# Memory layer: the second chunk's lower-order corrections go through ScalarE, a step is reordered, and two layer openings are rearranged

**Profiler page.** The page is one execution under the profiler, slowest core; times in us unless marked ns, Lnnn a source line. Parts: engine busy times, 40 slices in busy tenths (PEclk is TensorE's granted clock), DMA queues, the critical chain, the costliest instruction groups (busy, mean ns, idle before and its releaser), DMA issues. The chain is left out here.

```text
span 2037.7 us, 63138 instructions
## 1 busy us (share of the span) xinstructions
PE 1698.4 (83%) x26252; PEld 1008.9 (50%) x26252; DVE 1494.3 (73%) x2794; ACT 1013.2 (50%) x1745; POOL 878.7 (43%) x875
## 2 busy tenths in 40 slices
PE   6999999997389579898898889888873895898976
PEld 2222222222278246776677667767652782333432
DVE  4888888882756388888888878888727562678874
ACT  3787877775111354545454444445431123656653
POOL 2455444530635175656566555566505351112110
PEclk8899999999599779999999999999996896999988
DMA  6930000002122100000000000000021221000000
GB/s 253 417 133 1 2 1 1 2 1 94 42 60 65 47 7 19 19 20 10 21 21 15 19 19 19 9 19 19 19 100 39 61 66 47 1 0 11 5 11 16
DMA packets 55429, 88.19 MB, mean 43 GB/s; under 512 B 10112, under 2 KB 42240, under 8 KB 54784
## 3 DMA queue, kind: packets, MB, share of 16 engines
q1 hardware_dynamic: 50048, 73.90, 10.4%
q0 software_dynamic: 5120, 10.53, 1.6%
HBM read 27.47 MB, written 46.43 MB: 36 GB/s over the span
## 5 line engine op out<-in xcount | busy, mean ns | idle before, releaser
L1095 DVE TENSOR_REDUCE work<-psum 128x1 f32<-128x512 f32 x512 | 325.7, 685 | 67.1 <-PE psum L933 54.6
L1026 ACT ACTIVATE work<-psum 128x512 f32<-128x512 f32 x512 | 277.8, 597 | 91.1 <-PE psum L944 78.9
L933 PE MATMUL psum<-work 32*128 32x512 bf16 x1024 | 197.5, 396 | 13.1 <-POOL work L875 6.0
L944 PE MATMUL psum<-work 32*128 32x512 bf16 x1024 | 199.6, 384 | 9.4 <-ACT work L1026 9.4
L1678 POOL TENSOR_TENSOR work<-work,w 128x512 f32<-128x512 f32 x128 | 139.5, 1090 | 126.7 <-DVE work L1764 125.1
L1688 POOL TENSOR_TENSOR work<-work 64x512 f32<-64x512 f32 x128 | 162.4, 1269 | 24.7 <-PE psum L1351 16.9
L1329 PE MATMUL psum<-xn,w 128*128 128x256 f32 x512 | 145.4, 409 | 30.3 <-DVE work L1770 20.7
L1566 ACT ACTIVATE work<-psum 128x512 f32<-128x512 f32 x128 | 76.4, 597 | 177.5 <-PE psum L1329 176.6
L2183 POOL DMA_INDIRECT moe_out<-work x96 | 98.2, 1023 | 117.8 <-DVE work L2398 98.0
L956 PE MATMUL psum<-work 128*32 128x512 f32 x1024 | 137.2, 608 | 4.9 <-ACT work L1026 4.9
L933 PEld LDWEIGHTS psum<-work 32*128 32x128 bf16 x1024 | 45.0, 92 | 191.7 <-DVE work L1095 115.1
(11 more groups left out here) (332 smaller groups left out, 3867.6 us busy)
## 6 DMA issues: line engine op xcount, KB each, us to landing
moe_in<-sq SPq DMA_DIRECT2D x64, 512.0 KB, 6.4
sq<-work SPq DMA_DIRECT2D x320, 32.0 KB
work<-expert_w SPq DMA_DIRECT2D x2, 4624.0 KB, 14.7
work<-moe_in SPq DMA_DIRECT2D x52, 129.0 KB, 2.2
rs<-moe_out SPq DMA_DIRECT2D x16, 256.0 KB, 4.3
w<-weights SPq DMA_DIRECT2D x1, 3440.0 KB, 14.1
x<-x_in SPq DMA_DIRECT2D x4, 512.0 KB, 6.3
out<-x SPq DMA_DIRECT2D x8, 256.0 KB, 2.0
```

What stands on the lines that cost most here:

```text
L933: mm = pe.matmul(bank_of("max", n), qop[rows(r), Q % QBUF, part, qt * P:(qt + 1) * P], kop[rows(r), Q // KV % 2, part, :], start=part == 0 ...
L944: mm = pe.matmul(bank_of("exp", n), kop[rows(r), Q // KV % 2, part, kt * P:(kt + 1) * P], qop[rows(r), Q % QBUF, part, :], start=part == 0 ...
L1026: act.activation(E[:, kt % 2, r, :], bank_of("exp", n), ACT.Exp).then_inc(exped, 1)
L1095: dve.tensor_reduce(mx[:, Q % 2, qt, r:r + 1], bank_of("max", n), AX.X, ALU.max).then_inc(maxed, 1)
```

**Starting point.**

| | us |
|---|---|
| median of 3 runs | 2048.98 (2044.7 to 2053.01) |
| profiled execution's own time | 2039.6 |
| its span in the profile | 2037.7 |
| mean granted TensorE clock | 0.934 of full speed |

**Task.**

```python
# memory layer; 16 heads of 64, segments of 32 tokens
xn = (x - mu) / jnp.sqrt(var + 1e-05) * ln_g + ln_b
q, k, v = jnp.split(xn @ w_qkv, 3, axis=-1)
def step(carry, inp):                     # one segment
    mem, z = carry
    scores = jnp.where(mask, einsum(q_s, k_s) * SCALE, -jnp.inf)      # q_s, k_s after rope
    sdpa = einsum(softmax(scores), v_s)
    sq, sk = elu1(qn_s), elu1(kn_s)
    mem_out = einsum(sq, mem) / (einsum(sq, z)[..., None] + 1e-06)
    out = beta * mem_out + (1.0 - beta) * sdpa
    prev_v = einsum(sk, mem) / einsum(sk, z)[..., None]
    mem = mem + einsum(sk, v_s - prev_v)
    z = z + sk.sum(axis=2)
    return (mem, z), out
```

**Patch.** It has three parts. (1) In the memory layer, the second segment's half of a second chunk is copied to dch by ScalarE, as the first chunk's already was. (2) The steady step has a new order on TensorE, ScalarE and VectorE. (3) In the memory layer the normalisation goes in pairs (b, b + 4), so that the first pair holds all that units 0 to 3 read, with other banks; its last parts are interleaved with the first projections, and four of the scalings by ln_g and ln_b come later. In the attention layer, TensorE and GpSimd start the first scores after fewer waits, and the dequantisation of the tail's weights runs at the end of the score loop.

```diff
 # attention layer
-        pool.wait_ge(zeroed, ONE + 6)
+        pool.wait_ge(zeroed, ONE + 5)
-        norm_pe(pe, s, done, first_operands, first_kept, arrive=...)     # ended with a wait for all of normed
-        s.rest_there(pe)
-        pe.wait_ge(zeroed, ONE + 6)
+        norm_pe(pe, s, done, first_operands, first_kept, arrive=..., keep=2)   # waits for all but the last pair
+        pe.wait_ge(s.logged, ONE + done // 2 + PAIRS)
-        pe.wait_ge(s.normed, ONE + done + B)
         for i in range(STEPS):
+            if i == 1:
+                pe.wait_ge(s.normed, ONE + done + B)
+                s.rest_there(pe)
+                pe.wait_ge(zeroed, ONE + 6)
...
-            if i == 4:
+            if i == MAXIMA:
                 s.dequantise(dve)
 # memory layer, DMA queue: one segment's half for each chunk
-                for i in range(1 + c):
-                    sp.wait_ge(d_ready, cnt(u, 4, 2 * c + i + 1))
+                sp.wait_ge(d_ready, cnt(u, 4, 2 * c + 1))
 # PE, opening: norm() now holds the turns, centres, variances and the first two projections
+            centers(3)
+            variances(2)
+            pe.wait_ge(affine, ONE + 2)
+            project(0, 0)
+            pe.wait_ge(s.logged, ONE + first_pair + 3)
+            variances(3)
+            project(0, 1)
...
 # PE, step
             values(u + 1, 2)
+            values(u + 1, 3)
             inner_keys(u, 1)
-            if u + 2 < UNITS:
-                project(u + 2, 0)
-            values(u + 1, 3)
             recall_queries(u, 1, (masked, cnt(u + 1, 2, 1)))
-            inner_queries(u, 1)
             if u + 2 < UNITS:
+                inner_queries(u, 1, lambda: project(u + 2, 0))
                 project(u + 2, 1)
 # ACT, step
+            softmax_exp(u, 1)
             grams_kept(u, 0)
             grams_kept(u, 1)
             exponent(u + 1, 2)
             values_kept(u + 1, 0)
-            softmax_exp(u, 1)
...
             keys_kept(u, 1, 1)
+            second_half_placed(u, 0, (0,))
             exponent(u + 1, 4)
-            second_half_placed(u)
+            second_half_placed(u, 0, (1,))
...
             values_kept(u + 1, 2)
+            values_kept(u + 1, 3)
+            softmax_exp(u + 1, 0)
+            if chunk(u, 1) < LAST:
+                second_half_placed(u, 1)
             if u + 2 < UNITS:
                 exponent(u + 2, 0)
-            values_kept(u + 1, 3)
-            softmax_exp(u + 1, 0)
 # DVE: opening, then step
+            scale_pair(2)
+            scale_pair(3)
             density_math(0)
...
+            row_weights(u, 0)
             if u:
                 add_out(u - 1)
-            row_weights(u, 0)
             take_projection(u + 1, 1)
             sum_keys(u + 1, 0)
             row_weights(u, 1)
+            chain(u, 0, 0)
             turn(u, 0)
-            chain(u, 0, 0)
             turn(u, 1)
```

More of the change, by code:

```diff
@@ L67, in turn_arrived, with norm_pe @@
     return mm
-def norm_pe(pe, s, done, between=None, before_last=None, arrive=None):
+def norm_pe(pe, s, done, between=None, before_last=None, arrive=None, keep=0):
     first = done // 2
@@ L101, in norm_pe @@
     variances(3)
-    pe.wait_ge(s.normed, ONE + done + B)
+    pe.wait_ge(s.normed, ONE + done + B - keep)
 EPS = 1e-5
@@ L915, in first_kept @@
             pe.wait_ge(misc_read, ONE + 2)
-        norm_pe(pe, s, done, first_operands, first_kept, arrive=lambda p: pe.wait_ge(s.x_loaded[p], 16))
-        s.rest_there(pe)
-        pe.wait_ge(zeroed, ONE + 6)
+        norm_pe(pe, s, done, first_operands, first_kept, arrive=lambda p: pe.wait_ge(s.x_loaded[p], 16), keep=2)
+        pe.wait_ge(s.logged, ONE + done // 2 + PAIRS)
         def bank_free(which, n):
@@ L1242, in infini_layer @@
     KB, PR, PQ, TURNS = 0, 3, 5, (2, 7)
+    first_pair = done // 2
+    pair_batches = lambda p: (p, p + B // 2)
+    pair_view = lambda a, p: a.rearrange("p (s b t) -> p b s t", s=2, b=B // 2)[:, p]
+    cent_banks = lambda p: (PQ, PQ + 1) if p % 2 else (KB, KB + 1)
+    result_banks = lambda p: (PR, PR + 1) if p % 2 else TURNS
+    var_banks = lambda p: TURNS if p == 3 else result_banks(p)
+    banks = lambda pair: s.psum[:, pair[0]:pair[1] + 1, :]
     def cnt(u, per_unit, n):
@@ L1253, in infini_layer @@
     LAST = 7
-    def moves(u, c):
-        return ONE + u // 4 * (4 * 128 + 3 * 256) + u % 4 * 384 + (384 if c else 128)
     def kept(u, c, n):
@@ L1297, in _ @@
     def _(sp):
-        read_results(sp, s, range(2, B))
+        read_results(sp, s, (1, 5, 2, 6, 3, 7))
         start_counters(sp, s.next_counters, s.freed, done // B)
@@ L1313, in _ @@
+                for st in range(2):
+                    for g in range(G):
+                        sp.dma_start(dch[64 * st:64 * st + 32, 256 * g:256 * g + 256], D[part(g), 0, st, :]).then_inc(moved, 16)
     @block.tensor
     def _(pe):
[L1315 to L1319, removed]
-            pe.wait_ge(result_added, ONE + 2 * p + 2)
@@ L1322, in _, with turn_results, centers @@
-        norm_pe(pe, s, done, arrive=arrive)
-        pe.wait_ge(affine, ONE + B)
-        pe.wait_ge(consts, ONE + 4)
+        def turn_results(p):
+            for b, bank in zip(pair_batches(p), result_banks(p)):
+                turn_arrived(pe, s, b, 16, s.bank(bank)).then_inc(arrived, 1)
+        def centers(p):
+            pe.wait_ge(result_added, ONE + 2 * p + 2)
+            for b, bank in zip(pair_batches(p), cent_banks(p)):
+                mm = pe.matmul(s.bank(bank), s.cent[:, :], s.x[:, batch(b)], start=True, stop=True)
+            mm.then_inc(s.cent_ready, 1)
@@ new lines, in variances, with norm @@
+        def variances(p):
+            pe.wait_ge(s.squared, ONE + first_pair + p + 1)
+            for b, bank in zip(pair_batches(p), var_banks(p)):
+                mm = pe.matmul(s.bank(bank), s.avg[:, :], s.rs[:, batch(b)], start=True, stop=True)
+            mm.then_inc(s.var_ready, 1)
+        def norm():
+            turn_results(0)
+            centers(0)
+            turn_results(1)
+            centers(1)
+            variances(0)
+            variances(1)
+            pe.wait_ge(s.logged, ONE + first_pair + 1)
+            turn_results(2)
+            pe.wait_ge(s.logged, ONE + first_pair + 2)
+            turn_results(3)
+            pe.wait_ge(s.normed, ONE + done + 2)
+            centers(2)
+            pe.wait_ge(s.normed, ONE + done + 4)
+            centers(3)
[5 more added lines that the diff above has]
+            project(0, 1)
+            pe.wait_ge(s.logged, ONE + first_pair + PAIRS)
+            pe.wait_ge(consts, ONE + 4)
@@ L1416, in recall_queries, with inner_queries @@
                 recall(PQ, u, c, QUERY)
-        def inner_queries(u, c):
+        def inner_queries(u, c, between=None):
             pe.wait_ge(turned, cnt(u, 2, 2))
@@ L1431, in inner_queries @@
                                           skip_group_check=True, tile_position=(32 * g, 32 * g))
+            if between:
+                between()
             pe.wait_ge(gram_kept, cnt(u, 2, c + 1))
@@ L1444, in update_state @@
             pe.wait_ge(*kept(u, c, 4))
-            pe.wait_ge(moved, moves(u, c))
-            if c == 0:
-                pe.wait_ge(d_placed, cnt(u, 1, 1))
+            pe.wait_ge(moved, cntp(u, 7 * 128, (m + 1) * 128))
+            pe.wait_ge(d_placed, cntp(u, 7, m + 1))
             for k in range(CH):
@@ L1474, in opening_step @@
         def opening_step():
-            project(0, 0)
-            project(0, 1)
             for n in range(4):
@@ L1479, in opening_step @@
                 values(0, n)
-            scores(0, 0, (affine, ONE))
+            scores(0, 0, (s.normed, ONE + done + B))
             project(0, 6)
@@ L1485, in opening_step @@
             densities(0)
-            scores(0, 1, (affine, ONE))
+            scores(0, 1, (s.normed, ONE + done + B))
+            pe.wait_ge(affine, ONE + B)
         def step(u):
@@ L1514, in step @@
             values(u + 1, 2)
+            values(u + 1, 3)
             inner_keys(u, 1)
+            recall_queries(u, 1, (masked, cnt(u + 1, 2, 1)))
             if u + 2 < UNITS:
-                project(u + 2, 0)
-            values(u + 1, 3)
-            recall_queries(u, 1, (masked, cnt(u + 1, 2, 1)))
-            inner_queries(u, 1)
-            if u + 2 < UNITS:
+                inner_queries(u, 1, lambda: project(u + 2, 0))
                 project(u + 2, 1)
+            else:
+                inner_queries(u, 1)
             densities(u + 1)
@@ L1551, in closing_step @@
             out_projected(u)
+        norm()
         opening_step()
@@ L1561, in _, with squares, roots @@
         act.activation(betas[:, 1, :], s.mem_beta, ACT.Sigmoid, scale=-1.0).then_inc(beta_ready, 1)
-        norm_act(act, s, done, twice=True)
+        act.preload_act_table_set("natural_log_exp_and_others")
+        def squares(p):
+            act.wait_ge(s.cent_ready, ONE + first_pair + p + 1)
```

(67 more changed lines are left out.)

**Estimate beforehand.** TensorE, with VectorE close behind, was taken to set the memory layer's step time; 20 us from the steps, 5 from the attention opening and 8 from the memory opening made 33 off 2048.98, so 2016 us, range 2002 to 2036.

**Effect.** The kernel now needs 2.8% less time.

| | before | after |
|---|---|---|
| median, us | 2049.89 (2044.7 to 2053.01, 4 runs) | 1991.26 (1989.87 to 1995.94, 4 runs) |
| ratio (95% interval) | | 0.972 (0.9695 to 0.9746) |
| profiled execution, its span | 2039.6, 2037.7 | 1995.94, 1993.7 |
| memory layer, first turn to first output sum | 120.5 | 105.7 |
| the 14 steps after that | 675.1 | 644.1 |

The kernel is 58.6 us faster, 2.8% by the ratio; I had forecast 33 us. The profiled execution of before is among the fastest of its kernel and that of after is the slowest of its own, so the two traces show only 44 us of this.

The account below looks back on a forecast made before the run.

Parts of the forecast that it names:

- these three waits: Memory layer's steady steps: TensorE waits for a correction, a projection's last reader and the DMA into dch, 41.7 us in all.
- a third of the saving would come back as waits on VectorE: Memory layer's steps: of 30 us saved a third returns as waits on nearly full VectorE, so 20 us remain.
- these two: Memory layer's steps: VectorE also loses its waits for the exponential and for the output sum; no size given.
- half of the correction's wait would go: Memory layer's steps: values(u + 1, 3) ahead of inner_keys covers the second chunk's wait, about half of 17.0 us, 8.5 us.
- The third term: Memory layer's steps: project(u + 2, 0) behind the queries' recall covers most of 13.5 us, say 10.
- the DMA wait was worth its 11.2 us: Memory layer's steps: with ScalarE placing the half, the wait for the DMA into dch goes whole, 11.2 us.
- each edit's wait can be added up: Memory layer's steps: savings on the three TensorE waits, 11.2, 8.5 and 10 us, were summed to 30 us.
- Placing costs ScalarE 3.3 us that it has: Memory layer's steps: eight copies at 0.41 us each, 3.3 us, fit in time that ScalarE spends idle.
- The attention opening: Attention layer's start: the identity cast no longer holds GpSimd's first query operands; first maxima then wait for VectorE's normalisation; 5 us gained.
- The memory opening: Memory layer's start: first projection placed between the variances and the scalings spread out, 8 us gained.
- The strongest way to a slower kernel: Memory steps: copies and late projection hold VectorE 2 us in 15 steps, 30 us: about 2046; within 0.5% 0.09, slower 0.03.
- Its second figure: The same slower case if the openings give nothing: 2055 us; chance of slower 0.03.

**Why the gain was larger than forecast.**

The forecast was 33 us: 20 in the memory layer's steps, 5 in the attention layer's opening, 8 in the memory layer's. The steps' 20 were 11.2 for the wait on the DMA, 8.5 for half of the wait on the correction and 10 for the wait on a projection's last reader, less a third. Measured were 58.6 us, 2049.89 to 1991.26. With the steps put back as before and both openings new the kernel took 2031.5 us beside 2051.9 of before: 20.4 us for the openings and, against 1991.3, 40 for the steps. (A correction is v minus what the memory recalls. A chunk is a pair of segments, and its corrections must stand in the tile dch before TensorE's update of the memory's state; "placing" is the half of a second chunk's later segment, copied into dch by ScalarE and no longer sent by DMA.)

**The main cause: steps bound by TensorE's waits lost 38 of the 43 us of the three, because placing and order were changed together.** The order alone, with the DMA kept, gave 13 us (2018.4 against 2031.5), the placing alone 6 to 8 (2023.4), both together 40. TensorE's busy time in 14 steps hardly changed (594.8 and 596.3 us); its idle time fell from 80.4 to 47.8 us (stretch less busy time). The wait on the correction (17.0 us) and the wait on the DMA into dch (13.5 in these 14 steps, 11.2 in the stretch that the forecast took) vanished, and the one for the projection's reader went from 12.8 to 4.8; 5 us came back as "issue" gaps that the profile gives no reason for.

- *That TensorE sets the time of a step and these three waits are its loose time* was right.
- *That a third of the saving would come back as waits on VectorE, "nearly full"*, 30 us shrunk to 20, is the step that failed. VectorE was busy 579.3 of 675.2 us and had 95.9 us of idle time in the 14 steps, now 66.9. Some of its waits did rise, as forecast: the one for the recall from 12.0 to 24.9 us, one for GpSimd from nothing to 11.6. But more went, above all the wait ahead of the output's addition (27.2 us, now 3.0) and the one for the exponential (10.2 us, no longer among its waits). The forecast named these two and gave them no microseconds. Putting ScalarE's and VectorE's old order of the first half of the step back cost 13 us by the median (2004.7; runs from 1997.5 to 2009.8), and brought them back at 16.2 and 8.7 us, with 8.7 us of TensorE's wait for the first chunk's correction.
- *That half of the correction's wait would go, 8.5 us*, was a term too small. The second chunk had 13.6 of the 17.0 us, and the first chunk's 3.4, left out, went too. With TensorE's old order alone put back, 13.1 us of it came back in the second chunk. The third term, 10 us for the projection's reader, measured 8.0.
- *That the DMA wait was worth its 11.2 us* was right about the old order alone and wrong about the new one. Placing alone, under the old order, gave 6 to 8 us (2023.4 against 2031.5); taking it out of the whole change cost 27 us (2018.4). In one step of each order, the update started 12.7 and 12.9 us after the second chunk's first correction, once the DMAs had landed, since sixteen issues of 0.71 us on average stand in one row. Under the old order TensorE's other work lasted until 0.93 us before that, so most of the row was hidden; with the new order it ended 2.0 us before, and the wait is 23.1 us in 14 steps. Sending half of them from ScalarE's queue brought 17 of the 27 us back (2001.0), with the same bytes and the same number of DMAs: the row of issues in one queue was the limit, not the transfer. The Trainium skill, Perfetto Trace Analysis, section "DMA Instruction — HWDGE (DVE, Sync)", has the sequencer held until an issue's descriptors are generated, with the data's movement outside the profiled duration. The trace agrees: the next issue starts within 0.05 us of the end of the one before it, and the update starts 1.4 us after the last issue ends.
- *That each edit's wait can be added up* failed. The order alone gives 13 and the placing alone 6 to 8, about 20 in all where the whole is 40. The parts unlock each other. The kernels with one part undone lose 27 (placing), 8 (TensorE's order) and 13 us (the other two engines' order); their sum, 48, is above 40, though four runs of each do not settle that difference.
- *Placing costs ScalarE 3.3 us that it has*: right. 3.40 us for eight copies, and the profile shows nobody waiting for them.
- *The attention opening, 5 us*: right in kind. The first maxima come at 29.3 to 32.2 us in the seven traces with the new opening, against 35.7, and in six of them the layer's last products with the values start 5 to 8 us earlier, in the last (the whole change's) 4 us. What is left of it once the expert layer has run varies by as much from run to run: the memory layer opens at 664 to 673 us, against 671.9.
- *The memory opening, 8 us*: too small. In the trace with the openings alone it took 110.1 us up to the first output sum, against 120.5, so it gave 10.4 us. With the whole change it took 105.7; the stretch reaches into the second step, so the new order has a part in that. What I had left out is the clock. Before, TensorE idled 7.69 us ahead of the first projection, until VectorE's last scaling ended at 707.89 us, and ran the next 8 us at a granted clock of 0.50, the lower level, 1.2 GHz; with the projection among the variances it ran at 1.00, 2.4 GHz. Stretches of the kernel before, then after (us, PE, PEld, DVE, ACT, POOL busy, granted clock, DMA share, GB/s):

```profile
708.00:716.00 8.00, 7.02 (x24) 4.26 (x28) 4.99 (x11) 3.59 (x6) 3.59 (x4) 0.50 0.01 4
```

```profile
695.90:704.00 8.10, 6.04 (x33) 3.10 (x31) 5.03 (x9) 7.68 (x12) 2.37 (x2) 1.00 0.01 3
```

Over the whole opening the mean granted clock was 0.81 before, 0.88 with the openings alone and 0.90 after. Its 1512 matmuls were busy 89.3, 84.2 and 81.1 us: 5.1 of the 10.4 us, and 8.2 of the 14.8. The Trainium skill, TensorE: Matmul & The Clock Gate, section "What's actually happening", names 1.2 GHz as the state after idling and 2.4 GHz as the busy one; the trace agrees.

The strongest way to a slower kernel, the copies and the late projection holding VectorE in its order, did not come about: its wait for ScalarE at a projection is 5.5 us in 14 steps, 5.3 before. Its second figure, 2055 us if the openings gave nothing, was added up wrongly: 2049 less 20 plus 30 is 2059.

Left open: the "issue" gaps of TensorE (gaps for which the profile names no releaser), 15.1 and 9.0 us in two groups of the steps after, which no experiment was made for; the split of the openings' 20.4 us, of which the traces show about 15 (4 ahead of the memory layer, 10 in its opening) and for which no kernel had one opening alone; why the steps gave 40 us by the medians, 39 against the trace with the openings alone and only 31 against the trace of before, whose TensorE was busy 7 us less in the same steps; and why the DMA's return costs 27 us where its wait is 23, though VectorE then waits too (14.6 us for the update, 1.0 in the whole change).

**What to carry to other kernels.**

A wait in the profile prices what its removal gives under the present order only. Where two paths of about equal length meet (here, in one step before, 12.7 us of DMA issues with their landing and 11.8 us of matmuls with their waits), shortening either gave little (6 to 8 and 13 us) and shortening both gave more than the sum (40), so add up the length of each path to the meeting point, not the wait that ends last. Many small DMAs in one queue are such a path: count issues, not bytes. And an idle stretch ahead of matmuls can cost twice, as the 7.69 us did here: once as idle time and once as the lower clock of the 8 us behind it.

**What was not expected of the hardware.**

- An issue of a 32 KB DMA holds its queue for 0.6 us (median 0.592 us before, 0.624 us on ScalarE's queue), and in a row the issues take 0.71 to 0.74 us each on average (16 in 11.4 us, 8 in 5.94 us), since single ones hold the queue for 0.9 to 1.5 us. On ScalarE's queue that time is ScalarE's: it is 1.7 times what the copies of the same data cost (3.40 us).
- The kernels differ in how much their own runs spread: before 2038.9 to 2057.5 us over nine runs, the whole change 1989.9 to 1995.9 over four, the second queue 1999.6 to 2002.4. Why was not looked into.
